# A two-layer vision tower on one core: the second softmax's division moved from VectorE into TensorE's transposes

**Profile.** One profiled execution on the slowest core, in us unless ns is written; L12 is line 12 of the kernel. 1 busy time (PEld: TensorE's weight loads), 2 busy tenths in 40 slices (PEclk: granted clock), 3 DMA queues, 4 the chain that ended last, 5 costly groups with the idle time before them and its releaser, 6 DMA issues.

```text
span 2341.3 us, 57032 instructions
## 1 busy us (share of the span) xinstructions
PE 1851.1 (79%) x15478; PEld 1343.3 (57%) x15478; DVE 1630.8 (70%) x5038; ACT 1494.6 (64%) x6061; POOL 1123.0 (48%) x1611
## 2 busy tenths in 40 slices
PE   2678888888888888888888888888888735887780
PEld 2345556666665655555565666666666425776670
DVE  1366887888888878778787877888888533444443
ACT  0588787888887877777787877778888311222220
POOL 2323444455554444444444444444544334777771
PEclk9799998999999999999999989999998857879895
DMA  7844444455555544455444444444410137545446
GB/s 101 96 69 70 73 73 73 73 81 84 86 78 75 78 74 73 76 82 90 74 73 73 73 73 73 73 73 73 74 33 35 61 27 118 128 125 128 123 105 165
DMA packets 240081, 192.33 MB, mean 82 GB/s; under 512 B 89151, under 2 KB 220368, under 8 KB 239840
## 3 DMA queue, kind: packets, MB, share of 16 engines
q1 hardware_dynamic: 180576, 149.24, 40.7%
q10 hardware_dynamic: 42624, 27.05, 4.9%
q0 software_dynamic: 16640, 13.13, 2.5%
HBM read 170.41 MB, written 21.08 MB: 82 GB/s over the span
## 4 chain that ended last, share of the span: by engine, by line
PE 29%; DVE 23%; DMA 15%; ACT 15%; issue 11%; ACTq 3%; SPq 3%; POOL 1%; DVEq 0%; POOLq 0%
DMA gate_scratch<-combT 5%; DMA gates_b<-gate_scratch 5%; ACT e L989 5%; DVE p L1224 4%; DVE nmax L1206 3%; ACT p L999 3%; PE ps_o L724 3%; PE ps_b L911 3%; DVE us L1202 2%; DVE hid L1297 2%; ACTq L1112 2%; ACT us L940 2%; DVE xh_c L1261 2%; DMA y_scratch<-yo,dst 2%; PE ps_t L710 2%
## 5 line engine op out<-in xcount | busy, mean ns | idle before, releaser
L496 POOL TENSOR_SCALAR_AFFINE_SELECT e<-e 98x196 f32<-98x196 f32 x512 | 198.9, 389 | 686.3 <-ACT e L989 682.7
L989 ACT ACTIVATE e<-ps_s,nmax 98x196 f32<-98x196 f32 x1024 | 438.4, 452 | 91.2 <-DVE nmax L1206 90.9
L999 ACT ACTIVATE p<-e,rins 98x98 f32<-98x98 f32 (+1 forms) x1024 | 436.1, 454 | 1.6 <-POOL e L496 1.6
L1206 DVE TENSOR_REDUCE nmax<-ps_s 98x2 f32<-98x392 f32 x512 | 287.1, 561 | 167.2 <-PE ps_s L701 163.9
L504 POOL DMA_INDIRECT rows_scratch<-rows,posi x256 | 257.0, 1004 | 107.2 <-issue 101.1
L940 ACT ACTIVATE pt<-ps_t 98x294 f32<-98x294 f32 x512 | 229.5, 448 | 122.2 <-PE ps_t L710 117.4
L1224 DVE TENSOR_TENSOR p<-p,rins 98x294 f32<-98x294 f32 x512 | 302.9, 592 | 5.7
L582 POOL DMA_INDIRECT y_scratch<-yo,dst x264 | 256.6, 972 | 103.1 <-issue 66.5
L700 PE MATMUL ps_s<-xh_a,us 128*98 128x196 f16 x1024 | 232.0, 264 | 67.5 <-DVE us L1202 67.3
L1105 ACT ACTIVATE hT<-ps_b 128x128 f32<-128x128 f32 x264 | 73.1, 277 | 298.1 <-PE ps_b L911 204.7
L710 PE MATMUL ps_t<-ident,p 98*98 98x98 f32 x1536 | 244.3, 271 | 6.4 <-ACT pt L940 3.3
(11 more groups left out here) (254 smaller groups left out, 4793.1 us busy)
## 6 DMA issues: line engine op xcount, KB each, us to landing
gates_b<-gate_scratch SPq DMA_DIRECT2D x128, 392.0 KB, 5.4
xin<-in_x SPq DMA_DIRECT2D x192, 196.0 KB
xin<-in_x SPq DMA_DIRECT2D x192, 189.0 KB
wt<-in_E1W ACTq DMA_DIRECT2D x264, 96.0 KB
xr<-rows_scratch SPq DMA_DIRECT2D x264, 33.0 KB
raw<-y_scratch SPq DMA_DIRECT2D x32, 196.0 KB
y_scratch<-yo,dst POOLq DMA_INDIRECT x264
rows_scratch<-rows,posi POOLq DMA_INDIRECT x256
```

The costliest lines, as they stand in the source:

```text
L989: last = act.activation(e1[k % NA][:, b, :], ps_s[k % 2][0:LB, L * b:L * b + L], ACT.Exp, bias=nmax[k % NA][:, b:b + 1], accum_out=sums[k ...
L999: last = act.activation(p2[k % NA][:, LB * b:LB * b + LB * (b + 1)], e1[k % NA][:, b, 0:LB * (b + 1)], ACT.Exp, scale=rins[k % NA][:, 0, b ...
L1206: dve.tensor_reduce(nmax[k % NA][:], ps_s[k % 2][0:LB, 0:2 * L].rearrange("p (b m) -> p b m", b=2), AX, ALU.max, negate=True).then_inc(max ...
```

**Starting point.**

| | before |
|---|---|
| time, median of 3 runs | 2338.7 us (2330.36 to 2339.47) |
| profiled execution: its time / its span | 2343.11 us / 2341.3 us |
| busy, share of the span: PE | 1851.1 us, 79% |
| DVE | 1630.8 us, 70% |
| ACT | 1494.6 us, 64% |
| POOL | 1123.0 us, 48% |
| the division, DVE L1224, 512 instructions | 302.9 us, 592 ns mean |
| the transposes, PE L710, 1536 instructions | 244.3 us, 271 ns mean |
| the mask, POOL L496, 512 instructions | 198.9 us, 389 ns mean |
| chain that ended last, by engine | PE 29%, DVE 23%, DMA 15%, ACT 15%, issue 11% |
| of it DVE L1224 / PE L710 | 4% / 2% |
| mean granted TensorE clock | 0.895 of full speed |

**Computes.**

```python
scores = jnp.einsum('bhld,bhmd->bhlm', q, k) * E ** (-0.5)
attn = jax.nn.softmax(scores, axis=-1)
causal = jnp.tril(jnp.ones((L, L), dtype=bool))
attn = jnp.where(causal[None, None], attn, jnp.asarray(NEG_BIAS, attn.dtype))
attn = jax.nn.softmax(attn, axis=-1)          # second softmax
out = jnp.einsum('bhlm,bhmd->bhld', attn, v)
out = out.transpose(0, 2, 1, 3).reshape(B, L, H * D)
return jnp.einsum('blf,ef->ble', out, Wo)
```

**Patch.**

`scale_step` is gone from DVE, and with it its place "s" in the order. In its slot POOL runs `diag_step`: from the step's reciprocals, broadcast along the row, `affine_select` keeps those on the diagonal and writes 0 elsewhere, which gives two diagonal matrices of 98x98 (one for each block of rows) in a tile `dg` of two buffers. The three transposes become three ordinary f32 products of 98x98 by 98x98, p2 as the stationary side and the diagonal as the moving one, so that ps_t receives the transposed and divided block. PE waits for the exponential (e2_done) and the diagonals (dg_done) where it waited for the division (p2_done).

```diff
--- before.py
+++ after.py
@@ -20,7 +20,7 @@
 
 ORD_PE = "SVbDUNBCdPEcT"
 ORD_ACT = "etuxHbhNvcCdBD"
-ORD_DVE = "mrNubcCsdBD"
+ORD_DVE = "mrNubcCdBD"
 
 
 class Chain:
@@ -146,6 +146,7 @@
         rins = [sb(f"rins{i}", [LB, 2, 2, 2]) for i in range(NA)]
         p2 = [sb(f"p2{i}", [LB, 3 * LB]) for i in range(NA)]
         pt = [sb(f"pt{i}", [LB, 3 * LB]) for i in range(NA)]
+        dg = [sb(f"dg{i}", [LB, 2, LB]) for i in range(2)]
 
 
         h_b = sb("h_b", [128, L])
@@ -231,7 +232,7 @@
         a_cen, a_var, a_x = sem("a_cen"), sem("a_var"), sem("a_x")
         v_mm, v_evac, u_mm, u_hi, u_lo = sem("v_mm"), sem("v_evac"), sem("u_mm"), sem("u_hi"), sem("u_lo")
         s_mm, max_done, e1_done, mask_done, r_done = sem("s_mm"), sem("max_done"), sem("e1_done"), sem("mask_done"), sem("r_done")
-        e2_done, p2_done, t_mm, t_evac, pv_mm = sem("e2_done"), sem("p2_done"), sem("t_mm"), sem("t_evac"), sem("pv_mm")
+        e2_done, dg_done, t_mm, t_evac, pv_mm = sem("e2_done"), sem("dg_done"), sem("t_mm"), sem("t_evac"), sem("pv_mm")
         c_cen, c_var, c_x, c_self, c_vs, c_rs, c_rb, c_cs = sem("c_cen"), sem("c_var"), sem("c_x"), sem("c_self"), sem("c_vs"), sem("c_rs"), sem("c_rb"), sem("c_cs")
         x_self, hb_used = sem("x_self"), sem("hb_used")
         pa_self, pb_self, pc_self = sem("pa_self"), sem("pb_self"), sem("pc_self")
@@ -496,6 +497,15 @@
                 pool.affine_select(out=diag, in_=diag, compare_op=ALU.is_ge, fill=NEG, base=0,
                                    pattern=[[0, 2], [-1, LB]], channel_multiplier=1).then_inc(mask_done, 1)
 
+            def diag_step(n, k):
+
+                pool.wait_ge(r_done, SUB * n + k + 3)
+                if not (isinstance(n, int) and n == 0 and k < 2):
+                    pool.wait_ge(t_mm, SUB * n + k - 1)
+                each = rins[(k + 2) % NA][:, 1, :, 0:1].to_broadcast([LB, 2, LB])
+                pool.affine_select(out=dg[k % 2][:], in_=each, compare_op=ALU.is_equal, fill=0.0, base=0,
+                                   pattern=[[0, 2], [-1, LB]], channel_multiplier=1).then_inc(dg_done, 1)
+
             def scatter(n, c):
 
                 if c == 0:
@@ -556,6 +566,8 @@
                 for k in range(SUB):
                     if x := due(r, parity, k, 0, SUB - 1):
                         pool_stage_a(x[0], x[1])
+                    if x := due(r, parity, k, 2, SUB + 1):
+                        diag_step(x[0], x[1] - 2)
                     if x := due(r, parity, k, LN_AT[1], LN_AT[1]):
                         rstd_a(x[0])
                     x = due(r, parity, k, B_FROM, B_FROM + len(PARTS_B) - 1)
@@ -703,11 +715,13 @@
 
             def t_step(n, k):
 
-                pe.wait_ge(p2_done, SUB * n + k + 1)
+                pe.wait_ge(e2_done, SUB * n + k + 1)
+                pe.wait_ge(dg_done, SUB * n + k + 1)
                 shared(v_evac, "v")
                 shared(t_evac, "t")
                 for c in range(3):
-                    end = pe.transpose(ps_t[0:LB, LB * c:LB * c + LB], p2[k % NA][:, LB * c:LB * c + LB], ident[0:LB, 0:LB])
+                    end = mm(ps_t[0:LB, LB * c:LB * c + LB], p2[k % NA][:, LB * c:LB * c + LB], dg[k % 2][:, (c + 1) // 2, :],
+                             start=True, stop=True)
                 end.then_inc(t_mm, 1)
                 last["t"] = SUB * n + k + 1
 
@@ -1217,12 +1231,6 @@
                     lo, hi = (0 if at < SUB else 1), 2
                 dve.reciprocal(rins[at % NA][:, lo:hi], sums[at % NA][:, lo:hi].unsqueeze(3).to_broadcast([LB, hi - lo, 2, 2])).then_inc(r_done, 1)
 
-            def scale_step(n, k):
-                dve.wait_ge(r_done, SUB * n + k + 3)
-                part = p2[k % NA][:].rearrange("p (c m) -> p c m", m=LB)
-                each = rins[(k + 2) % NA][:, 1].rearrange("p b o -> p (b o)")[:, 1:4]
-                dve.tensor_tensor(part, part, each.unsqueeze(2).to_broadcast([LB, 3, LB]), ALU.mult).then_inc(p2_done, 1)
-
             def top2(K, X, dif_sem):
 
                 for c in range(4):
@@ -1361,7 +1369,7 @@
             def round_(r, parity):
                 for k in range(SUB):
                     for op in ORD_DVE:
-                        first, to = {"m": (-1, 14), "r": (0, 17), "s": (2, 17), "u": (-2, 12), "N": (LN_AT[2], LN_AT[2])}.get(
+                        first, to = {"m": (-1, 14), "r": (0, 17), "u": (-2, 12), "N": (LN_AT[2], LN_AT[2])}.get(
                             op, (B_FROM, B_FROM + len(PARTS_B) - 1) if op in "bcd" else (C_FROM, C_FROM + len(PARTS_C) - 1))
                         x = due(r, parity, k, first, to)
                         if x is None:
@@ -1371,8 +1379,6 @@
                             max_step(n, at + 1)
                         elif op == "r" and (at < SUB or last_pair(n)):
                             recip_step(n, at)
-                        elif op == "s":
-                            scale_step(n, at - 2)
                         elif op == "u" and at % 2 == 0:
                             u_lo_step(n, (at + 2) // 2)
                         elif op == "N":
```

**Predicted.** The prediction took PE, busy 87% in the main stage, as nearest its limit, with DVE and ACT waiting for it. From 2338.7 us it took 94 for the divisions and added 70 for PE's products: 2315 us, range 2250 to 2372.

**Effect.** New time over old: 1.0116, so slower.

| | before | after |
|---|---|---|
| time, median | 2334.62 us (2330.36 to 2339.47, 4 runs) | 2360.95 us (2358.14 to 2367.39, 4 runs) |
| ratio | | 1.0116, 95% interval 1.0081 to 1.0151 |
| busy PE / DVE / ACT / POOL | 1851.1 / 1630.8 / 1494.6 / 1123.0 us | 1948.9 / 1381.4 / 1496.4 / 1305.6 us |
| chain that ended last: PE / DVE / DMA | 29% / 23% / 15% | 52% / 5% / 15% |

The account below looks back on a forecast made before the run.

Parts of the forecast that it names:

- The gain: On DVE, removing 512 divisions (302.9 us busy) directly saves 94 us, about 4% of the chain, if nothing replaces them.
- TensorE's time: On PE, three transposes becoming f32 products take about 0.49 instead of 0.30 us a step, 97 us more.
- What of it lies on the path: Of PE's 97 us more, 70 us counts on the path; part falls into PE's shrinking waits for DVE.
- TensorE's wait for the division: In the main stage PE hardly waits for the division itself, 10.0 us; its known waits for DVE are for other work.
- GpSimd, forecast as off the path: POOL, 48% busy, holds 512 more selections, 199 us, a slot ahead of the transposes.
- The rival: PE alone sets the pace: whole 97 us shows, about 65 us of waits saved, 2371 us; slower by over 0.5%: 0.27.

**Why the prediction was wrong.**

**The main cause.** The change was forecast at 2315 us and took 2361 us, 1.2% more than before. VectorE's relief, which was to pay for TensorE's longer work, is taken back by a trip that no engine's work shortens: once for each pair of images the gates (the weights of the 8 experts) go through DRAM and back, about 9 to 10 us, and VectorE and TensorE stand still for the part of it that VectorE's other work between doesn't cover. That work was 7.1 us before, with two divisions in it, and 5.3 us after. The wait was 58.6 us in 1500 before, 99.5 after, and 114.3 with the division simply left out; over the whole execution 72.3, 120.1 and 131.7 us. Without the division, and nothing in its place, the kernel gained 13 us; where VectorE used the first pair's gates for all pairs, so that this wait was out on both sides, leaving out the division gained 91 us (2259.5 to 2168.7 us). The price of the products stays, and the change as a whole is a loss. With that wait taken out the same change is a gain of 27 us (2259.5 to 2232.6 us).

**The gain, forecast as 94 us.** It was the divisions' 4% of the chain of work that ended last, taken whole into the sum. It measured 13 us: with the division left out and nothing in its place the kernel went from 2335.3 to 2321.9 us. The step that failed is "this is the direct gain if nothing takes their place": something did, the wait for the gates. With that wait out the same removal gave 91 us; that it is so near 94 is in part luck, as the share is given to the percent, and one percent is 23 us. The page before had the warning: DMA held 15% of the same chain, 5% and 5% of it the gates' store and load, and the list of waits had `hid` waiting for them 58.6 us. A wait for something that the engine's own work doesn't shorten, and that already ends its idle time, grows by what that work gives up.

**TensorE's time, forecast as 0.49 us a step for 0.30.** It was 0.60 us (median over the 512 steps, 0.30 before): 154 us more over the kernel and not 97. TensorE's busy time as a whole rose by 98 us, from 1851.1 to 1948.9 us; that this is near the 97 forecast is luck: the rest of its busy time fell, and why stays open. In five stretches of 100 us its busy share went from 87% to 91%, where 93% was forecast. The step that failed is the halving of a product of 196 columns (0.165 us a record) to 98 columns. A record of 98 columns takes 0.10 us, as the transposes, three in 0.30 us, showed already; six take six times that. The weight loads go at the same distance here, six of them in 0.59 us:

```profile
1001.58 0.59 PEld L723 LDWEIGHTS ps_t<-dg,p 98*98 98x98 f32 x6 [0.29 <-issue]
```

The Trainium skill, in "TensorE: Matmul & The Clock Gate", section "Back-to-back issue gap", says that in a stream of loads and products both set the distance between products; the trace fits that, with loads and products both 0.10 us apart at 98 columns. The Trainium skill, in the same page's section "LDWEIGHTS", puts a load at its columns over 1.2, in ns, an estimate of 82 ns for 98 columns; the trace's 98 ns decides. No run here changed the number of weight columns, so that the load is the bound of these 0.10 us is argued and not shown.

**What of it lies on the path, forecast as 70 us.** By itself, with the division still on VectorE, the longer hold cost 10 us by the ratio (1.0042, 1.0008 to 1.0076), 13 us by the medians (2335.3 and 2347.9 us). With VectorE freed it cost 37 us (2321.9 to 2358.6 us, no selections); 37 paid and 13 gained make a loss of 24 us, where the change lost 26. With VectorE freed and the gates' wait gone it cost 64 us (2168.7 to 2232.6 us, with the selections). One number can't stand for it: the more the other waits are taken away, the more of TensorE's 154 us shows. Part of what didn't show was bought back by the clock: with the products alone the mean granted clock rose from 0.94 to 0.99 of full speed between 300 and 1800 us, an estimate of 75 us of full-speed time. That is one profiled execution of each kernel, but the clock of the whole execution was 0.879 to 0.900 in 29 runs of before and 0.906 to 0.931 in 10 with the products. That the longer work itself raised the clock is argued and not shown.

**TensorE's wait for the division, read as 10.0 us in 1500.** These 10.0 us are the wait of its weight loads; its products waited 1.7 us for the division in the whole execution. That TensorE hardly waits for the division holds.

**GpSimd, forecast as off the path.** Right. With the selections left out the changed kernel stood at 1.0093 of before (1.005 to 1.0137), with them at 1.0116 (1.0081 to 1.0151). With transposes instead of products it took 2316.6 us with the selections and 2321.9 us without.

**The rival, that TensorE sets the pace alone and the time is 2371 us.** It came near in time, partly by luck (97 us of price and 65 of waits saved, where 37 and 13 were measured), and had half of the mechanism. TensorE's share of the chain did rise from 29% to 52%, and VectorE's wait for scores from 121.7 to 259.3 us in 1500. But with the gates' wait out, TensorE did the same long products and the kernel took 2232.6 us. So TensorE's work wasn't the floor; the stalls between its work were.

**What to carry to other kernels.**

Before counting the relief of a busy engine as gain, look in the list of waits for what that engine's work doesn't shorten, a DMA trip above all, and what already makes it wait: the relief goes there first, and only what is left shortens the kernel. Such a wait is then worth more than either engine's work: taking it out altogether, with the first pair's gates used for all pairs, gave 72 us in the unchanged kernel and about 122 us in the changed one. Starting the trip earlier, using it later, or shortening it, as the last point below suggests, could give at most about that; none of these was tried. For TensorE, count records and their distance at the very shape, and don't scale the distance from a wider one.

**What the runs showed of the hardware.**

- An ordinary f32 product leaves two records and a transpose of f32 leaves one, at about 0.10 us each for 98 columns; three blocks take 0.60 us as products and 0.30 us as transposes.
- TensorE's clock was not a constant of the kernel. At the end of the stall for the gates, after TensorE had done nothing since about 1006.0, it fell to its lower level. In after, four stretches around one stall (busy of PE, PEld, DVE, ACT, POOL, then PEclk, DMA share, GB/s):

```profile
1000.00:1005.00 5.00, 5.00 (x56) 3.91 (x52) 3.87 (x10) 4.88 (x21) 4.37 (x9) 1.00 0.63 80
1005.00:1009.00 4.00, 1.26 (x10) 0.53 (x9) 0.94 (x2) 1.54 (x8) 0.96 (x2) 0.93 0.85 228
1009.00:1015.00 6.00, 6.00 (x48) 3.91 (x47) 2.74 (x8) 3.16 (x14) 2.67 (x5) 0.76 0.31 122
1015.00:1020.00 5.00, 4.83 (x43) 3.44 (x41) 1.93 (x6) 3.86 (x15) 1.66 (x4) 1.00 0.04 10
```

  PE was busy for 1.26 of 4.00 us, and the 6 us after it ran at a mean of 0.76, so about 3 us of them at half clock (1.2 of 2.4 GHz). The same product record, line 788, takes 0.33 us at full clock and lasted 0.51 us at 1008.75. So the stall costs more than its own length, here by an estimate of 1.4 us of full-speed time (0.24 of 6 us). The Trainium skill, in "TensorE: Matmul & The Clock Gate", section "HAM oscillation — how this bites in real kernels", describes a kernel whose TensorE falls to half clock at each wait for a DMA. The trace agrees for this stall.
- GpSimd took 188 us more work, at 368 ns a selection, with no measurable cost to the kernel.
- The trip of the gates has no fixed length. On SyncE's queue of the kernel before (start us, us, what), the last pair for which images are still loaded and the next one, for which none are:

```profile
1658.23 0.29 SPq L367 DMA_DIRECT2D gate_scratch<-combT  x1
1663.71 1.77 SPq L373 DMA_DIRECT2D gates_b<-gate_scratch  x4
1712.33 0.29 SPq L367 DMA_DIRECT2D gate_scratch<-combT  x1
1713.79 2.51 SPq L373 DMA_DIRECT2D gates_b<-gate_scratch  x4
```

  The load follows the store when that has landed, 5.48 us later for the first and 1.46 us for the second. So it is for all: 3.8 to 7.2 us for the first 28 pairs, about 1.5 us for the last four. In the three kernels without the wait it is the same (2.9 to 7.0 us, then 1.5), though their loop is written out. Before each of the 28 stores SyncE issues 12 image loads of 189 or 196 KB each on the same queue, the last of them about 11 us ahead; before the last four it issues none. That the store is held up by these loads is argued from this and not shown, as no run moved them behind it; if it is, about 4 us of each trip are to be had by their order alone.
